# Attention row maxima: one VectorE reduction over two PSUM banks

### Which function is being tuned?

```python
q = _apply_rope(proj(Wq))
k = _apply_rope(proj(Wk))
v = proj(Wv)
scores = jnp.einsum('bhqd,bhkd->bhqk', q, k) / math.sqrt(D_K)
scores = jnp.where(causal, scores, -jnp.inf)
attn = jax.nn.softmax(scores, axis=-1)
ctx = jnp.einsum('bhqk,bhkd->bhqd', attn, v)
return ctx.transpose(0, 2, 1, 3).reshape(B, S, D_MODEL) @ Wo.T
```

### What was edited?

One VectorE instruction takes the maxima of two neighbouring heads, from two neighbouring PSUM banks, and TensorE fills both banks before it signals. The maxima have the bank pairs (4, 5) and (6, 7); side work has bank 6 alone; the first MLP and the preparation of the first two attention chunks use the banks 0 to 4 and 6 in place of all eight. The scores keep banks 0 to 2 and the values bank 3. The estimates of the scheduler follow.

```diff
-SCORE, VALUE, MAXES, SIDE = (0, 1, 2), 3, (4, 5, 6), (6, 7)
+SCORE, VALUE, PAIRS, SIDE = (0, 1, 2), 3, (4, 6), (6,)
+SINGLE = (0, 1, 2, 3, 4, 6)
...
-                        free = [b for b in pool if b not in banks and self.free_at[b] <= now]
+                        free = [b for b in pool if b not in banks and self.free_at[b] <= now and (key[0] != "max" or self.free_at[b + 1] <= now)]
...
+                        if key[0] == "max":
+                            self.free_at[b + 1] = math.inf
+                            self.bank[key + (1,)] = (b + 1, self.fills[b + 1])
...
-        return [(PE, 30 + 0.43 * n + (70 if k == s // NG else 0), [(SPQ, ("loadq", s)), (SPQ, ("loadk", k)), *behind]),
-                (DVE, 1.05 * n + 110, [(PE, key)] + ([(DVE, ("tops", s - 2))] if s >= 2 else []), 0, [key + (0,)])]
+        return [(PE, 2 * (20 + 0.43 * n + (70 if k == s // NG else 0)), [(SPQ, ("loadq", s)), (SPQ, ("loadk", k)), *behind]),
+                (DVE, 2.1 * n + 110, [(PE, key)] + ([(DVE, ("tops", s - 2))] if s >= 2 else []), 0, [key + (0,), key + (1,)])]
...
-    mlp = {c: iter(mlp_steps(0, c, ANY)) for c in range(NC)}
+    mlp = {c: iter(mlp_steps(0, c, SINGLE)) for c in range(NC)}
...
-        first, second = prepare_steps(0, ANY), prepare_steps(1, ANY)
+        first, second = prepare_steps(0, SINGLE), prepare_steps(1, SINGLE)
...
-    mlp = {c: iter(mlp_steps(1, c, ANY, (7,) if c < 2 else ANY)) for c in range(NC)}
+    mlp = {c: iter(mlp_steps(1, c, ANY, SIDE if c < 2 else ANY)) for c in range(NC)}
...
-                e.tensor_reduce(mpart[:, s % 2, hh, t, k:k + 1], psum[:, b, 0:n], AX.X, ALU.max).then_inc(read[b], 1)
+                e.tensor_reduce(mpart[:, s % 2, 2 * hp:2 * hp + 2, t, k], psum[:, b:b + 2, 0:n], AX.X, ALU.max).then_inc(read[b], 1)
...
                 e.wait_ge(read[b], f)
-                i = e.matmul(psum[:, b, 0:n], qs[s % QS][0:KR, hh, tcol(t)], ks[k][0:KR, h, 0:n], start=True, stop=k != c)
-                if k == c:
-                    i = e.matmul(psum[:, b, n - P:n], identb[:], mask_qk[:], start=False, stop=True)
-                i.then_inc(filled[b], 1)
+                e.wait_ge(read[b1], f1)
+                for i in range(2):
+                    m = e.matmul(psum[:, b + i, 0:n], qs[s % QS][0:KR, 2 * hp + i, tcol(t)], ks[k][0:KR, h + i, 0:n], start=True, stop=k != c)
+                    if k == c:
+                        m = e.matmul(psum[:, b + i, n - P:n], identb[:], mask_qk[:], start=False, stop=True)
+                m.then_inc(filled[b], 1)
```

More of the change, by code:

```diff
@@ L369, in late_jobs @@
     if stage == "max":
-        s, hh, t, k = a
+        s, hp, t, k = a
         n = min(CH, P * (TPC * (s // NG) + t + 1) - CH * k)
-        return [(PE, 30 + 0.43 * n + (70 if k == s // NG else 0), [(SPQ, ("loadq", s)), (SPQ, ("loadk", k)), *behind]),
-                (DVE, 1.05 * n + 110, [(PE, key)] + ([(DVE, ("tops", s - 2))] if s >= 2 else []), 0, [key + (0,)])]
+        return [(PE, 2 * (20 + 0.43 * n + (70 if k == s // NG else 0)), [(SPQ, ("loadq", s)), (SPQ, ("loadk", k)), *behind]),
+                (DVE, 2.1 * n + 110, [(PE, key)] + ([(DVE, ("tops", s - 2))] if s >= 2 else []), 0, [key + (0,), key + (1,)])]
     if stage == "tops":
         s, = a
-        return [(DVE, 700, [(DVE, ("max", s, hh, t, k)) for hh in range(G) for t in range(TPC) for k in range(s // NG + 1)])]
+        return [(DVE, 700, [(DVE, ("max", s, hp, t, k)) for hp in range(G // 2) for t in range(TPC) for k in range(s // NG + 1)])]
     if stage == "rows":
@@ L487, in max_steps @@
         n = 0
-        for hh in range(G):
+        for hp in range(G // 2):
             for t in range(TPC):
                 for k in range(s // NG + 1):
-                    yield pending + [("max", (s, hh, t, k), (MAXES,))]
+                    yield pending + [("max", (s, hp, t, k), (PAIRS,))]
                     pending = [("rows", (s - 1,), (SIDE,))] if n == 1 and s else []
@@ L508, in make_plan @@
     taken = [0]
-    n_max = [G * TPC * (s // NG + 1) for s in range(STEPS)]
+    n_max = [G // 2 * TPC * (s // NG + 1) for s in range(STEPS)]
     def maxima(n):
@@ L1418, in proj2, with largest @@
                 e.tensor_tensor(rt[:, k, :], psum[:, b, :], rope[:, c % 2, k, :], ALU.mult).then_inc(read[b], 1)
-            def largest(s, hh, t, k):
-                b, f = place["max", s, hh, t, k, 0]
+            def largest(s, hp, t, k):
+                b, f = place["max", s, hp, t, k, 0]
                 n = min(CH, P * (TPC * (s // NG) + t + 1) - CH * k)
                 e.wait_ge(filled[b], f + 1)
-                e.tensor_reduce(mpart[:, s % 2, hh, t, k:k + 1], psum[:, b, 0:n], AX.X, ALU.max).then_inc(read[b], 1)
+                e.tensor_reduce(mpart[:, s % 2, 2 * hp:2 * hp + 2, t, k], psum[:, b:b + 2, 0:n], AX.X, ALU.max).then_inc(read[b], 1)
             def tops(s):
                 c, i = s // NG, s % 2
-                for hh in range(G):
+                for hp in range(G // 2):
                     for t in range(TPC):
-                        b, f = place["max", s, hh, t, c, 0]
+                        b, f = place["max", s, hp, t, c, 0]
                         e.wait_ge(read[b], f + 1)
@@ L1657, in val, with largest @@
                 i.then_inc(filled[b], 1)
[L1659 to L1662, removed]
+            def largest(s, hp, t, k):
+                (b, f), (b1, f1), (c, g) = place["max", s, hp, t, k, 0], place["max", s, hp, t, k, 1], divmod(s, NG)
+                n, h = min(CH, P * (TPC * c + t + 1) - CH * k), G * g + 2 * hp
+                if hp == 0 and t == 0:
                     e.wait_ge(sem[f"qrows{s % QS}"], 16 * PARTS * (s // QS + 1))
```

### Where does the old version spend its time?

One profiled execution on the slowest core, in us unless ns is written; L12 is line 12 of the kernel. 1 busy time (PEld: TensorE's weight loads), 2 busy tenths in 40 slices (PEclk: granted clock), 3 DMA queues, 4 the chain that ended last, 5 costly groups with the idle time before them and its releaser, 6 DMA issues.

```text
span 907.5 us, 14144 instructions
## 1 busy us (share of the span) xinstructions
PE 818.8 (90%) x4642; PEld 419.3 (46%) x4642; DVE 649.9 (72%) x1569; ACT 518.8 (57%) x1040; POOL 178.1 (20%) x230
## 2 busy tenths in 40 slices
PE   1598698979979999799999999999999998889998
PEld 1343495536757644334443333333333332247776
DVE  4479827887384689779899988899888881037463
ACT  2463202437656545356665676665667677748675
POOL 3356521573044113102100000000000000003030
PEclk9998559989989989879999999999999999999999
DMA  8001040010003611301300000000000000000000
GB/s 279 36 3 46 0 128 1 1 47 5 1 1 92 157 40 38 90 6 31 85 14 14 1 14 15 1 14 2 14 1 1 1 2 1 1 1 2 25 3 24
DMA packets 17173, 28.17 MB, mean 31 GB/s; under 512 B 3337, under 2 KB 14105, under 8 KB 16409
## 3 DMA queue, kind: packets, MB, share of 16 engines
q1 hardware_dynamic: 15202, 25.11, 9.6%
q10 hardware_dynamic: 864, 1.84, 0.6%
q0 software_dynamic: 1024, 0.13, 0.1%
HBM read 19.85 MB, written 4.21 MB: 27 GB/s over the span
## 4 chain that ended last, share of the span: by engine, by line
PE 80%; DVE 7%; issue 4%; ACT 4%; DMA 2%; SPq 2%; POOL 1%; DVEq 0%; ACTq 0%; POOLq 0%
PE psum L1594 17%; PE psum L1704 15%; PE psum L1687 14%; PE psum L1666 14%; PE psum L1501 5%; ACT prob L1142 2%; PE psum L1650 2%; PE psum L1689 1%; PE psum L1668 1%; DVE xn L1204 1%; DVE mpart L1424 1%; PE psum L1500 1%; PE psum L1483 1%; DMA fraw<-in_mlp_w 1%; DMA qs_early<-mrow 1%
## 5 line engine op out<-in xcount | busy, mean ns | idle before, releaser
L1142 ACT ACTIVATE prob<-psum 128x512 f32<-128x512 f32 (+3 forms) x640 | 301.8, 536 | 167.3 <-PE psum L1687 93.2
L1424 DVE TENSOR_REDUCE mpart<-psum 128x1 f32<-128x512 f32 (+3 forms) x640 | 348.7, 601 | 48.8 <-PE psum L1668 34.9
L1704 PE MATMUL psum<-prob,vaug 128*9 128x512 f32 (+3 forms) x1280 | 152.9, 537 | 0.2 <-DVE cu L1451 0.2
L1594 PE MATMUL psum<-hidH,fw 128*128 128x512 f32 x288 | 118.0, 410 | 4.2 <-issue 3.7
L1594 PE MATMUL psum<-hidL,fw 128*128 128x512 f32 x288 | 115.0, 399 | 0.0
L1400 DVE TENSOR_TENSOR hidL<-fg,hidH 128x512 fp32r<-128x512 f32 x64 | 45.1, 708 | 62.0 <-ACT hidH L1103 62.0
L1687 PE MATMUL psum<-qs_early,ks_early 74*128 74x512 bf16 (+3 forms) x224 | 81.4, 376 | 6.7 <-DMA qs_early<-mrow 6.2
L1666 PE MATMUL psum<-ks_early,qs_early 72*128 72x512 bf16 (+1 forms) x224 | 78.3, 373 | 3.9 <-DVE mpart L1424 1.9
L1666 PE MATMUL psum<-ks_early,qs_late 72*128 72x512 bf16 (+1 forms) x224 | 78.8, 358 | 0.1
L1687 PE MATMUL psum<-qs_late,ks_early 74*128 74x512 bf16 (+3 forms) x224 | 73.7, 358 | 2.3 <-ACT prob L1142 1.9
L1501 PE MATMUL psum<-mw,XT 128*128 128x512 f32 x128 | 69.4, 625 | 0.0
(11 more groups left out here) (168 smaller groups left out, 1228.7 us busy)
## 6 DMA issues: line engine op xcount, KB each, us to landing
fraw<-in_mlp_w SPq DMA_DIRECT2D x1, 2816.0 KB, 10.1
fw<-fraw SPq DMA_DIRECT2D x1, 2816.0 KB, 11.8
qs_early<-part_rows SPq DMA_DIRECT2D x24, 96.0 KB
ks_early<-part_rows SPq DMA_DIRECT2D x6, 384.0 KB
qs_late<-part_rows SPq DMA_DIRECT2D x24, 96.0 KB
ks_late<-part_rows SPq DMA_DIRECT2D x6, 384.0 KB
rope<-in_rope SPq DMA_DIRECT2D x8, 256.0 KB, 3.5
rows<-in_rows ACTq DMA_DIRECT2D x1, 1668.0 KB, 7.0
```

The source lines that it names most:

```text
L1142: e.activation(prob[:, slot, lo:CH], psum[:, b, lo:CH], ACT.Exp, scale=SCALE).then_inc(read[b], 1)
L1424: e.tensor_reduce(mpart[:, s % 2, hh, t, k:k + 1], psum[:, b, 0:n], AX.X, ALU.max).then_inc(read[b], 1)
L1594: m = e.matmul(psum[:, b, :], wt, act, start=i == 0, stop=i == n - 1)
L1704: i = e.matmul(psum[32 * hh:32 * hh + DK + 1, b, lo:CH], vaug[:, k, G * g + hh, :], prob[:, slot, lo:CH], start=k == 0, stop=last, skip_gr ...
```

### How long did it take before?

| | |
|---|---|
| median of 3 runs | 908.29 us |
| profiled execution | 909.35 us, span 907.5 us |
| TensorE matmul busy | 818.8 us (90%) |
| VectorE busy | 649.9 us (72%) |
| ScalarE busy | 518.8 us (57%) |
| maxima, line 1424 | 640 instructions, 348.7 us, first at 304.8 us, last at 748.6 us |
| exponentials, line 1142 | 640 instructions, 301.8 us |

### What was predicted before the run?

In attention TensorE and VectorE were taken as nearly full, with TensorE becoming the limit almost at once. From 908.3 us, 10 us of gain came off and 4 us were added back: about 902 us, range 887 to 917.

### What happened to the run time?

New time over old: 1.0239, so slower.

The changed kernel takes 930.31 us (median of 4 runs, 926.79 to 933.81) against 909.34 us (median of 4, with one more run of the kernel before): ratio 1.0239, 95% interval 1.0181 to 1.0297. It is slower by about 21 us. The profiled execution has a span of 930.8 us.

A forecast was written before the change was run, and what follows sets the result against it.

The forecast's parts named there:

- TensorE becomes the limit almost at once: Attention, full key tile: TensorE needs 2.70 us before masks and transposes, VectorE falls from 2.72 to about 2.42 us.
- 320 reductions less save 49 us of VectorE: Maxima in attention: 640 reductions become 320, each with 153 ns fixed cost, saving about 49 us of VectorE time.
- A gain of 6 to 14 us from shorter waits: Attention, over 350 us: 6 us from the chain's share of VectorE's maxima, more from "issue" after such waits.
- 4 us are taken back: Maxima, side work and first MLP: fewer buffers and banks were to cost 4 us of the gain.
- The strongest way to the other side: Attention: VectorE left empty 0.3 us or more each time, TensorE blocks in fixed order, near 918 us; slower had chance 0.27.
- a value block does not fit beside a pair being filled: Attention: during one reduction, about 1.21 us, TensorE does 0.43 us of matmuls; a value block of 0.98 us is too long.
- The change was said to act from about 400 us: Attention, from about 400 us to 750 us, was named as the stretch where the change acts.

### Why was the prediction wrong?

The main cause of the measured outcome is that side work had one bank, and that bank was half of one of the only two pairs that the maxima have. While side work (a projection or a transpose) holds it, one pair is shut and VectorE and TensorE take turns on the other: of the 320 pair products, the scheduler's list puts 182 on the free pair and 138 on the shared one. With all side work moved to the three score banks, and no other line altered, the list has 160 on each, and the changed kernel took 912.81 us in place of 930.31, within noise of the kernel before (ratio 1.0011, interval 0.9983 to 1.0039). Moving only the twelve side products that prepare later chunks of queries gave 922.18 us. It takes both parts, pairs and the shared bank: single reductions over four banks, with side work on one of them, took 910.27 us (ratio 0.9998); there a side use shuts one buffer of four.

- **TensorE becomes the limit almost at once, so VectorE's saving buys little.** Right. From 450 to 760 us TensorE does 2092 matmuls in 310 us against 2082, though VectorE is busy 263.1 us in place of 272.0. With the pairs undisturbed, the kernel still was not faster.
- **320 reductions less save 49 us of VectorE.** Wrong by more than half: busy time fell from 348.7 to 326.9 us. The fixed part was put at 153 ns, read from the length of one instruction. Back to back, the next reduction starts before the last one has ended, so more than half of that fixed part is hidden already; 68 ns an instruction were saved.
- **A gain of 6 to 14 us from shorter waits, put at 10 in the sum.** This step failed: none was found. In the changed kernel the waits of TensorE's weight loads for the maxima grew from 36.3 to 41.9 us. Where they did shrink, nothing followed: they fell to 26.7 us with all side work on the score banks (912.81 us) and to 16.6 us with single reductions over four banks (910.27 us), and both kernels only equal the kernel before.
- **4 us are taken back for two buffers in place of three, the shared bank and six banks in the first MLP.** This is the step that failed most. Taking side work off the shared bank gives back 17.5 us (930.31 - 912.81; 19 us if each is set against the kernel before as measured beside it, 909.34 and 911.13 us). In the kernel before, the maxima never used bank 7, and the scheduler's list puts 46 of the 53 side products there; the change took that free bank away. Two pairs and six banks in the first MLP cost nothing clear of noise, as the kernel with side work on the score banks has both. The Trainium skill says in "Perfetto Trace Analysis", section Optimization Strategy, that a gap which keeps coming back on the engine that should be full can mean that too little PSUM is free for the next tile. The trace agrees: from 330 to 450 us TensorE stood idle for 15.3 us in place of 6.8, and for 6.9 us with side work on the score banks.
- **The strongest way to the other side: some 50 side uses and many value blocks (eight matmuls each) leave VectorE empty for 0.3 us each, about 918 us.** The side uses were the right mechanism: 17.5 us over the 53 side products of that list is 0.33 us each. That the mean comes so near is partly luck, as no row stood behind the 0.3 us and the uses differ: by the run with twelve of them moved, those cost 0.68 us each and the other 41 about 0.23 us. Fifty times 0.3 us on top of 908.3 is already 923 us, so 918 us still counts on a part of the gain that did not come. The other half, that a value block does not fit beside a pair being filled, is not borne out as a main cost: with side work off the pairs, pairs and value blocks together cost at most noise.
- **Where it happens was not forecast.** The change was said to act from about 400 us, but the row maxima of step 3 (of the 16 attention steps, counted from 0) were already 12.4 us late at 367 us. Of the about 21 us, some 16 are lost up to step 7: with single reductions and the old banks in those steps the kernel took 914.39 us. There the projections of two chunks run beside short steps. TensorE did 718 matmuls from 330 to 450 us in place of 846.

A stall that looks like the cause is not the main one: TensorE stood 7.95 us near 400 us, waiting for the row maxima of step 4, and the kernel before stood 5.49 us at the same point:

```profile
385.52 0.61 PE L1687 MATMUL psum<-qs_early,ks_early 74*128 74x512 bf16 x1 [5.49 <-DMA qs_early<-mrow]
```

Asking for the maxima earlier cut the wait to 2.6 us and the kernel still took 928.67 us; it did 812 matmuls from 330 to 450 us, but fell behind later.

What stays open: how the 17.5 us divide between waiting on the shared bank at run time and the order that the scheduler chose because of it. Each kernel with other banks also got another order, so no run here parts the two. The scheduler's own estimates, unchecked by a run, put the end of TensorE's list 2.1 us later with the change, and 8.6 us earlier again with side work on the score banks; most of the measured 21 us they did not foresee. With each bank of a pair handed over by itself, in the order and banks of the changed kernel, the time was still 928.92 us.

### What carries over to other kernels?

Count buffers in the unit in which they are handed over: three single banks beside a free bank for side work became two pairs, one of them shared, and this cost 17.5 us although the instruction itself got cheaper. A wait is worth its length only if the engine's other work does not cover it: 19.7 us less of such waits (36.3 to 16.6) bought nothing here. Price a merged instruction by the distance between two in a row, not by the length of one, and ask first whether the engine that it relieves is the one that sets the pace. When a long stall catches the eye, take it away by itself before calling it the cause.

### What did the runs show of the hardware?

Reductions from PSUM overlap when they follow each other. In VectorE's timeline of the kernel before, one, two and three full reductions in a row:

```profile
559.48 0.68 DVE L1424 TENSOR_REDUCE mpart<-psum 128x1 f32<-128x512 f32 x1
...
618.76 1.28 DVE L1424 TENSOR_REDUCE mpart<-psum 128x1 f32<-128x512 f32 x2
...
578.06 1.88 DVE L1424 TENSOR_REDUCE mpart<-psum 128x1 f32<-128x512 f32 x3
```

Each further one adds 0.60 us where one alone takes 0.68. In the changed kernel, one and two full pairs:

```profile
559.69 1.22 DVE L1428 TENSOR_REDUCE mpart<-psum 128x2 f32<-128x1024 f32 x1
...
564.66 2.35 DVE L1428 TENSOR_REDUCE mpart<-psum 128x2 f32<-128x1024 f32 x2
```

A further pair adds 1.13 us. A pair thus saves 2 x 0.60 - 1.13 = 0.07 us, and 320 of them 22 us, close to the 21.8 us measured. The Trainium skill, in "Vector Engine (DVE) Microarchitecture Reference", section 5.2 Measured stream behaviour on trn2, gives about 75 ns per instruction after queue overlap, for streams of 32-bit integers. By that page an estimate would be 24 us. The trace agrees, with 21.8 us over 320 instructions, 68 ns each.

TensorE's granted clock was lower around its stalls: in the changed kernel it was 0.73 on average from 380 to 400 us and 0.76 from 400 to 420 us, where the kernel before had 0.59 and then 1.00 at once (1.00 is 2.4 GHz, and 0.50 is the other level, 1.2 GHz). The changed kernel also fell to the lower level once where the kernel before did not, after TensorE had stood still four times, for 0.42 to 1.00 us, from 352 to 358 us. Stretches by time, before and then after:

```profile
360.00:365.00 5.00, 5.00 (x38) 2.96 (x37) 4.41 (x10) 2.57 (x6) 1.29 (x2) 1.00 0.09 33
```

```profile
360.00:365.00 5.00, 5.00 (x23) 1.79 (x21) 1.30 (x2) 2.08 (x6) 0.00 (x0) 0.50 0.19 52
```

At the lower level TensorE did 23 matmuls in these 5 us in place of 38, though both kernels show it busy throughout.
